# One gathered chunk in 96 is fetched row by row by SyncE and copied into the ring

### What is the reference?

```python
x = x + gnn(layernorm(x), W, a_self, a_neigh, bias, edge_weight, src, dst)
# gnn, for each head:
feats = x @ W[h]                                   # 6250 x 64
z = (feats @ a_self)[src] + (feats @ a_neigh)[dst] # one number for each edge
e = where(z > 0, z, 0.2 * z) * edge_weight
alpha = softmax of e over the edges with the same src
out[n] = relu(sum over the edges of n of alpha * feats[dst] + bias)
# then
x = x + layernorm(moe(layernorm(x)) + layernorm(x))
```

### What does the change do?

Of every four ring turns from turn 4 on, the last chunk of the last turn is left out by GpSimd: 8 chunks of 880. SyncE stores the row numbers of these chunks to memory and loads them into one partition; for each chunk it reads 128 row numbers into registers, eight at a time, issues 128 transfers of one row each into one of two side buffers, waits until all have landed and TensorE has freed the slot, and copies the buffer into the ring with one transfer. VectorE waits for this copy in the group concerned. The loops of GpSimd, ScalarE and VectorE now have four ring turns in a body and run 8 times; turns 1 to 3 stand ahead of them, written out.

```diff
+SIDE_TURNS = 4
+SIDE_FIRST = LOOPS - (LOOPS - 1) // SIDE_TURNS * SIDE_TURNS
+SIDES = (LOOPS - 1) // SIDE_TURNS
+SIDE_CHUNK = RING * GROUP - 1
+SIDE_REGS = 8
...
+        def gathered(turns, j, last):
+            return last if j == RING - 1 and last is not None else turns * (16 * GROUP)
+
+        def last_gathered(k, t):
+            return k * (16 * (GROUP * SIDE_TURNS - 1)) + 16 * (GROUP * (SIDE_FIRST + t + 1) - (t == SIDE_TURNS - 1))
...
+            sp.wait_ge(slots_ready, PIECES)
+            sp.wait_ge(edge_start, 2)
+            first = RING * GROUP * (SIDE_FIRST + SIDE_TURNS - 1) + SIDE_CHUNK
+            apart = RING * GROUP * SIDE_TURNS
+            sp.dma_start(side_list.rearrange("(k p) -> p k", p=P),
+                         slot_col[:, first:first + apart * (SIDES - 1) + 1:apart],
+                         allow_slow_non_contiguous=True).then_inc(side_listed, 16)
+            sp.wait_ge(side_listed, 16)
+            sp.dma_start(side_cols, side_list.rearrange("(a n) -> a n", a=1)).then_inc(side_listed, 16)
+            sp.wait_ge(side_listed, 32)
+
+            def fetch_side(k, b):
+                for r in range(0, P, SIDE_REGS):
+                    at = slice(k * P + r, k * P + r + SIDE_REGS) if isinstance(k, int) else bass.ds(k * P + r, SIDE_REGS)
+                    rows = nc.values_load_multi_w_load_instructions(
+                        side_cols[0:1, at], engines=[sp.engine], min_val=0, max_val=PADDED - 1,
+                        skip_runtime_bounds_check_because="a row number is a node of an edge, or a partition")[1]
+                    for n, row in enumerate(rows):
+                        sp.dma_start(side[r + n:r + n + 1, b, :], table[bass.ds(row, 1), :]).then_inc(side_fetched, 16)
+
+            def place_side(k, b):
+                turn = k * SIDE_TURNS + SIDE_FIRST + SIDE_TURNS - 1
+                sp.wait_ge(side_fetched, 16 * P)
+                sp.sem_clear(side_fetched)
+                sp.wait_ge(parts_ready, turn * RING)
+                sp.dma_start(rows_ring[:, SIDE_CHUNK, :], side[:, b, :]).then_inc(side_placed, 16)
...
+            for k in range(2):
+                fetch_side(k, k)
+                place_side(k, k)
+            with sp.Fori(1, SIDES // 2) as i:
+                for b in range(2):
+                    side_free(2 * i + b - 2)
+                    fetch_side(2 * i + b, b)
+                    place_side(2 * i + b, b)
...
-            def gather(j):
+            def gather(j, aside=None):
                 pool.sem_inc(gather_started, 1)
                 for c in range(GROUP * j, GROUP * (j + 1)):
+                    if c == aside:
+                        continue
                     pool.indirect_dma_start(rows_ring[:, c, :], None, table,
...
-            with pool.Fori(1, LOOPS) as i:
+            for i in range(1, SIDE_FIRST):
                 for j in range(RING):
                     gather_again(i, j)
+            with pool.Fori(0, SIDES) as k:
+                for t in range(SIDE_TURNS):
+                    for j in range(RING):
+                        gather_again(k * SIDE_TURNS + (SIDE_FIRST + t), j, SIDE_CHUNK if t == SIDE_TURNS - 1 else None)
...
-                    vec.wait_ge(rows_gathered[j], (turn + 1) * (16 * GROUP))
+                    vec.wait_ge(rows_gathered[j], gathered(turn + 1, j, i_now[1]))
+                    if j == RING - 1 and i_now[2] is not None:
+                        vec.wait_ge(side_placed, i_now[2] * 16 + 16)
...
-            with vec.Fori(1, LOOPS) as i:
+            for i in range(1, SIDE_FIRST):
                 i_now[0] = i
...
+            with vec.Fori(0, SIDES) as k:
+                for t in range(SIDE_TURNS):
+                    i = k * SIDE_TURNS + (SIDE_FIRST + t)
+                    i_now[0], i_now[1], i_now[2] = i, last_gathered(k, t), k if t == SIDE_TURNS - 1 else None
...
```

More of the change, by code:

```diff
@@ L145, in gnn_ffn @@
         in_bucketT = low[:, 7488:7744].rearrange("p (b n) -> p b n", b=2)
+        side = low[:, 0:2 * TABLE].rearrange("p (b f) -> p b f", b=2)
+        side_cols = low[0:1, 2 * TABLE:2 * TABLE + SIDES * P].bitcast(I32)
         slot_row = slots[:, 0:1024]
@@ L347, in gnn_ffn @@
         consts_ready = sem("consts_ready")
-        masked_ready = sem("masked_ready")
+        side_listed = sem("side_listed")
+        side_fetched = sem("side_fetched")
+        side_placed = sem("side_placed")
         columns_counted = sem("columns_counted")
@@ L405, in gnn_ffn @@
         std_ready = sem("std_ready")
-        stats_done = sem("stats_done")
         xn_ready = sem("xn_ready")
@@ L470, in gnn_ffn @@
         run_list = nc.dram_tensor("run_list", (P * LIST,), I32).ap()
+        side_list = nc.dram_tensor("side_list", (SIDES * P,), I32).ap()
         parts2 = [nc.dram_tensor(f"parts2_{n}", (ROWS2, REC2), F16).ap() for n in range(COPIES)]
@@ L562, in _, with side_free @@
                                  ).then_inc(copies_loaded[q], 16)
+            sp.wait_ge(slots_ready, PIECES)
[22 more added lines that the diff above has]
+                sp.dma_start(rows_ring[:, SIDE_CHUNK, :], side[:, b, :]).then_inc(side_placed, 16)
+            def side_free(k):
+                sp.wait_ge(side_placed, k * 16 + 16)
+            for k in range(2):
[6 more added lines that the diff above has]
+                    place_side(2 * i + b, b)
+            if SIDES % 2:
+                side_free(SIDES - 3)
+                fetch_side(SIDES - 1, 0)
+                place_side(SIDES - 1, 0)
             sp.wait_ge(route_known, 1)
@@ L664, in gather, with gather_again @@
                                             ).then_inc(rows_gathered[j], 16)
-            def gather_again(i, j):
+            def gather_again(i, j, aside=None):
                 if j % (RING // 2) == 0:
@@ L669, in gather_again @@
                 pool.wait_ge(parts_ready, RING * i + (j - RING + 1))
-                gather(j)
+                gather(j, aside)
             for j in range(RING):
@@ L1208, in stage_indices @@
                 for n in range(first, first + RING // 2):
-                    act.wait_ge(rows_gathered[n], turn * (16 * GROUP))
+                    act.wait_ge(rows_gathered[n], gathered(turn, n, i_act[1]))
                 at = slice((s + 4) * GROUP, (s + 4) * GROUP + HALF) if isinstance(s, int) else \
@@ L1212, in stage_indices @@
                 act.copy(idx[:, first * GROUP:first * GROUP + HALF], slot_col[:, at]).then_inc(indices_staged, 1)
-            i_act = [0]
+            i_act = [0, None]
             def edge_step(s, j):
@@ L1229, in _ @@
                 edge_step(s, s)
-            with act.Fori(1, LOOPS) as i:
+            for i in range(1, SIDE_FIRST):
                 i_act[0] = i
@@ L1233, in _ @@
                     edge_step(RING * i + j, j)
+            with act.Fori(0, SIDES) as k:
+                for t in range(SIDE_TURNS):
+                    i = k * SIDE_TURNS + (SIDE_FIRST + t)
+                    i_act[0], i_act[1] = i, last_gathered(k, t)
+                    for j in range(RING):
+                        edge_step(i * RING + j, j)
             for s in range(LOOPS * RING, GROUPS + 2):
@@ L1318, in _ @@
             vec.memset(eps[:, :], LN_EPS).then_inc(consts_ready, 1)
-            vec.memset(masked[:, :], MASKED).then_inc(masked_ready, 1)
+            vec.memset(masked[:, :], MASKED)
             vec.wait_ge(iota_ready, 5)
@@ L1766, in edge_step @@
                     coming.append(buckets_of(vec, s - 3))
-            i_now = [0]
+            i_now = [0, None, None]
             for g in range(2):
@@ L1781, in _ @@
                 step.restart()
+            with vec.Fori(0, SIDES) as k:
+                for t in range(SIDE_TURNS):
+                    i = k * SIDE_TURNS + (SIDE_FIRST + t)
+                    i_now[0], i_now[1], i_now[2] = i, last_gathered(k, t), k if t == SIDE_TURNS - 1 else None
+                    coming.append(buckets_of(vec, i * RING - 4))
+                    for j in range(RING):
+                        edge_step(i * RING + j, j)
+                    coming.clear()
+                    step.restart()
             coming.append(buckets_of(vec, LOOPS * RING - 4))
```

### What did one profiled run look like?

One profiled execution on the slowest core, in us unless ns is written; L12 is line 12 of the kernel. 1 busy time (PEld: TensorE's weight loads), 2 busy tenths in 40 slices (PEclk: granted clock), 3 DMA queues, 4 the chain that ended last, 5 costly groups with the idle time before them and its releaser, 6 DMA issues.

```text
span 2090.2 us, 67269 instructions
## 1 busy us (share of the span) xinstructions
PE 1383.5 (66%) x21474; PEld 1047.4 (50%) x21474; DVE 1579.6 (76%) x5093; ACT 1314.3 (63%) x5611; POOL 1169.1 (56%) x1160
## 2 busy tenths in 40 slices
PE   1321365653676666767677677767676378999997
PEld 0211144542455555555555555555565265566665
DVE  9899899994778878878878878788788784344445
ACT  4666057752778788888788788888888363322221
POOL 1676048767777777777777777777777330000000
PEclk9555599975656656575656565565756589999999
DMA  8001013356333333333333333333333001000000
GB/s 262 5 7 25 0 25 49 64 34 91 106 107 108 106 107 107 107 108 106 108 107 107 107 107 108 106 108 107 107 107 107 24 1 48 21 20 20 10 20 30
DMA packets 124395, 157.16 MB, mean 75 GB/s; under 512 B 65382, under 2 KB 95546, under 8 KB 124347
## 3 DMA queue, kind: packets, MB, share of 16 engines
q0 software_dynamic: 59264, 121.41, 23.2%
q1 hardware_dynamic: 65082, 35.16, 6.5%
HBM read 135.72 MB, written 20.77 MB: 75 GB/s over the span
## 4 chain that ended last, share of the span: by engine, by line
PE 29%; issue 21%; DVE 18%; DMA 14%; POOL 13%; DVEq 3%; ACT 1%; SPq 0%; POOLq 0%; ACTq 0%
DMA arena<-table,idx 12%; POOL arena L662 10%; PE psum L983 8%; PE psum L993 8%; PE psum L895 6%; DVE arena L1691 5%; PE psum L740 3%; POOL parts L646 3%; DVE arena L1481 2%; DVEq L461 2%; DMA parts<-arena,put 1%; PE psum L858 1%; DVE ez L1714 1%; PE psum L946 1%; DVE arena L1364 1%
## 5 line engine op out<-in xcount | busy, mean ns | idle before, releaser
L662 POOL DMA_INDIRECT arena<-table,idx x880 | 844.1, 959 | 268.8 <-issue 212.7
L1691 DVE SCALAR_TENSOR_TENSOR arena<-arena,shrink,psum 128x65 f32 x1760 | 491.5, 279 | 61.9 <-DVE arena L1691 1.8
L1197 ACT ACTIVATE arena<-psum,neg_max 128x64 f32<-128x64 f32 x1760 | 383.8, 329 | 117.3 <-DVE mx L1760 117.3
L895 PE MATMUL psum<-arena 64*32 64x65 f32 x14080 | 281.0, 285 | 9.2 <-DVE arena L1691 3.4
L858 PE MATMUL psum<-ident_b,in_bucket 128*128 128x128 bf16 x220 | 54.7, 248 | 322.0 <-DVE ez L1714 318.1
L1177 ACT COPY ss_blocks<-ss_rows 32x4 f32 x1760 | 247.6, 187 | 11.9 <-issue 4.2
L895 PEld LDWEIGHTS psum<-arena 64*32 64x32 f32 x14080 | 220.5, 135 | 46.0 <-issue 17.0
L883 PE MATMUL psum<-ident,arena 128*128 128x128 f32 x880 | 223.1, 401 | 2.5 <-ACT arena L1197 2.1
L875 PE MATMUL psum<-ident,arena 128*128 128x128 f32 x880 | 222.8, 405 | 2.3 <-DVE arena L1730 2.2
L740 PE MATMUL psum<-arena 128*96 128x64 f16 (+1 forms) x1744 | 91.8, 207 | 195.5 <-DVE arena L1481 98.2
L646 POOL DMA_INDIRECT parts<-arena,put x120 | 171.3, 1427 | 54.6 <-issue 32.0
(11 more groups left out here) (303 smaller groups left out, 2463.6 us busy)
## 6 DMA issues: line engine op xcount, KB each, us to landing
arena<-table,idx POOLq DMA_INDIRECT x880
table<-arena SPq DMA_DIRECT2D x49, 132.0 KB, 1.7
X<-in_x_dram SPq DMA_DIRECT2D x1, 6144.0 KB
out_dram<-arena SPq DMA_DIRECT2D x11, 512.0 KB, 2.9
parts<-arena SPq DMA_DIRECT2D x4, 1040.0 KB, 10.7
parts<-arena,put POOLq DMA_INDIRECT x232, 2.1
arena<-parts SPq DMA_DIRECT2D x12, 256.0 KB, 4.9
arena<-in_L_ffn_W_dram SPq DMA_DIRECT2D x4, 256.0 KB, 3.4
```

The lines of the kernel that those rows point to most:

```text
L662: pool.indirect_dma_start(rows_ring[:, c, :], None, table, bass.IndirectOffsetOnAxis(ap=idx[:, c:c + 1], axis=0)).then_inc(rows_gathered[j ...
L895: mm = pe.matmul(bank[3 + 2 * b + e][h * ROWS:(h + 1) * ROWS, c * (F_OUT + 1):(c + 1) * (F_OUT + 1)], probs[at, b, c * P + h * ROWS:c * P ...
L1197: e = act.activation(probsT[:, b, at], bank[b][:, at], ACT.Exp, bias=neg_max[:, LANES * j + 1 + c:LANES * j + 2 + c])
L1691: ins = vec.scalar_tensor_tensor(here, here, shrink[:, j % 3, n:n + 1], bank[3 + 2 * (j % 2) + e][:, c * (F_OUT + 1):(c + 1) * (F_OUT + 1) ...
```

### What were the times without the change?

| what | before |
|---|---|
| median of three runs | 2093.91 us |
| the profiled execution's own time | 2092.1 us |
| its span in the trace | 2090.2 us |
| busy: TensorE matmul, VectorE, ScalarE, GpSimd | 1383.5, 1579.6, 1314.3, 1169.1 us |
| first and last gather start | 517.2, 1628.1 us |
| longest wait of SyncE, for the route of the expert layer | 1215.4 us |
| software queue (the gathers, mostly) | 59264 packets, 121.41 MB, 23.2% |
| hardware queue | 65082 packets, 35.16 MB, 6.5% |
| code fetched | 25 and 24 packets, 0.41 and 0.19 MB |

### Faster or slower?

The kernel needs nearly the same time, 0.42% more.

The changed kernel takes 2101.87 us, the median of seven runs (2100.61 to 2103.69), against 2093.91 us before, by now the median of seven runs too: a ratio of 1.0042, with a 95% interval from 1.0031 to 1.0054. (The ratios given here are those on record; they differ from the quotient of the two medians by up to 0.0006.) It is 8 us slower; 10 us faster was forecast. The profiled execution has a span of 2099.8 us, 9.6 us more than before.

The account below looks back on a forecast made before the run. The prediction took GpSimd's issue of gathers to bound the edge stage; 2093.9 us less 10.1 us for 8 gathers, with nothing counted for the loops, gave 2083.8 us, predicted as 2084 us, range 2077 to 2097 us.

Parts of the forecast that it names:

- the longer loop bodies leave fewer jumps; I count nothing for that: Loops of the edge stage: longer bodies mean fewer jumps back, counted as no gain and no cost.
- the room of VectorE: Edge stage: VectorE's wait for gathered rows, 156.6 us over 220 groups, lets it follow a faster GpSimd by 0.71 us a group.
- GpSimd's issue set the pace: Edge stage: GpSimd's issue of gathers sets the pace, 1.26 us each, 238 in a stretch of 300 us.
- what was reckoned, 10.1 us: Edge stage: 8 of 880 gathers taken from GpSimd at 1.26 us each save 10.1 us, all on the path.
- GpSimd's idle time ahead of the gathers, 268.8 us: Before the 880 gathers: nearly all 268.8 us are issue, GpSimd waiting for nobody; the ring never holds it up.
- The rival that the forecast gave most room: SyncE at 1.2 us a row: 154 us a chunk, VectorE waits 34 us at seven places, about 2320 us; slower overall 0.18.
- the estimate of 0.5 to 0.7 us: SyncE's time for each single-row transfer with register loads, 64 to 90 us a chunk; 0.33 us of each transfer is issue.

### Why was the prediction wrong?

The forecast was 2084 us, 10 us faster; measured were 2101.87 us, 8 us slower. The main cause is the longer body of VectorE's loop, which the forecast passed over with "the longer loop bodies leave fewer jumps; I count nothing for that". This is the step that failed, a term put at nothing without a reason. At each of the seven jumps back VectorE's sequencer stands still for 3.47 to 4.06 us, where the jump of the short loop cost 0.22 us. The seven jumps put VectorE 27.2 us behind its starts in the kernel before; it was 0.4 us ahead at the first and makes up 18.8 us behind the jumps, and 7.9 us are left at the last group. Each run is set against the kernel before as it ran beside it. With the long loops alone, and all 880 gathers on GpSimd, the kernel took 2104.14 us against 2091.97 us (ratio 1.0057); with the rows fetched aside and only VectorE's and GpSimd's loops long, 2102.57 us (1.0045); with VectorE's loop short again and nothing else changed, 2093.37 us (1.0002).

That the standstill is a reload of code is read from the fetches: the queue that fetches code has 24 packets in the whole kernel before and 199 in the changed one, none before and 162 after from 640 to 1600 us. With the rows fetched aside it has 55 when VectorE's loop is short and 126 when that loop alone is made long. The Trainium skill, in "Runtime: NRT & Kernel Launch", section "Instruction fetch mechanics", says that an engine other than TensorE holds 32 KiB of code in two blocks of 16 KiB, filled in sequence, and that a taken jump to a place outside these two blocks has to wait for a fetch. The trace agrees: in the kernel before the short loops run from 640 to 1600 us with no code fetched, and in the changed one VectorE's long loop stands still at each of its seven jumps back. With VectorE's loop alone made long, these 71 packets more are 0.59 MB, for 34 more turns of its code (8 rounds of 4 turns, and 3 turns ahead of them, less one). By an estimate from these two numbers a turn of VectorE's code is 17 KB at the most, since code fetched twice is counted twice; by the page's 32 KiB, one turn would fit and four would not. No run made the body two or three turns long, so where the limit lies is not shown.

The second error is the room of VectorE. The forecast took its wait ahead of each group, put down to the gathered rows, as 0.71 us a group of room. Most of that is VectorE's own load of eight registers, 0.6 us long, which sits in the same gap; the rows came only a little later, and so the profile named them. Between the jumps of the changed kernel VectorE makes up about 2.5 us in 23 groups, 0.11 us a group. With one gather left out in each of 35 turns, 44 us less for GpSimd, the kernel took only 25 us less by the ratio (2070.87 against 2096.62 us), which is 0.11 us for each of the 220 groups; VectorE then waited for rows no more and still stood 0.60 us ahead of each group. Reckoned from these numbers, with 0.71 us of room the 3.9 us that a jump adds would have been made up in six groups, long before the next jump; with 0.11 us it takes more than the 24 groups to it. So the loss needed both errors; no run had the long loop and the larger room.

What held: GpSimd's issue set the pace before, and 8 gathers fewer are worth about what was reckoned, 10.1 us. The forecast read GpSimd's idle time ahead of the gathers, 268.8 us, as nearly all its own; 212.7 us are, and 54.6 us are put down to TensorE, which frees the slots. But these are 179 gaps of 0.305 us each on the mean, as are the 698 others, so the ring cost GpSimd nothing that the trace shows. With 8 gathers left out and VectorE's and ScalarE's loops as before, the kernel took 2087.04 us against 2096.62 us, 9 us less by the ratio (2.7 to 6.0 thousandths; these 8 chunks were fetched by nobody). In the changed kernel this relief was worth little, since VectorE, behind by the jumps, hardly waited for the rows: 27.1 us of its idle time ahead of the groups are put down to them, against 156.6 us before. With the same long loops and all 880 gathers kept, the last group started 8.6 us late, against 7.9 us. No run has the fetch aside, a short loop of VectorE and GpSimd relieved of whole gathers together, so whether the idea gains with all rows fetched stays open.

The rival that the forecast gave most room, that SyncE needs 1.2 us a row and comes too late, did not happen: a row took 0.51 us, inside the estimate of 0.5 to 0.7 us (0.22 us of it for the transfer's issue, where the forecast had 0.33), and a chunk was done 55 us ahead of its copy. With the 1024 transfers alone added to the kernel before, the time was 2094.29 us against 2091.97 us (ratio 1.0011, 1.0001 to 1.0021), 2 us at the edge of what the runs can tell.

### What carries over to other kernels?

A loop body made longer to treat one turn in several differently is not free: look whether code is fetched during the loop, and at the idle time of each engine's first instruction behind the jump. Here a body that was fetched anew each round cost more than the work that was taken out. A wait that the profile puts down to the last releaser may hide the engine's own register loads in the same gap, so its length is no measure of how much faster the engine could go; the pace at which it catches up after a delay, or a run that frees the releaser, is. And before one engine is relieved, ask how much faster the engine behind it can follow; here it was 0.11 us a group.

### What did the runs show of the hardware?

A jump back to code that had to be fetched again stopped VectorE for 3.47 to 4.15 us, seven times in each of the three traces with its long loop, against 0.22 us for the jump of the short loop. GpSimd's loop of four turns was not fetched again in the run that had it with the short loops of the others (25 packets of code, against 24 before).

The length of a gather on GpSimd hardly depended on its rows: 0.87 us for 2 rows, 0.95 us for 128. At these two lengths, giving another engine 126 of 128 rows relieves GpSimd of 0.08 us; only a gather left out as a whole was worth its 1.26 us.

GpSimd's gathers are longer on the mean in the traces in which VectorE is behind the rows: 972 ns in the changed kernel and 982 ns with one gather left out in each turn, against 959 ns before. The median hardly moves (953, 957 and 953 ns), so it is some gathers that are longer, up to 1.47 us. With one gather left out in each turn no more code was fetched than before (23 packets on the queue), so a reload is not needed for it; whether it is the ring, full to GpSimd's limit, or a meeting with VectorE's work was not tried.
